# A state-space mixer with channels on partitions, gates computed as in-projection steps, and an out-projection in three split products

### What is the reference?

```python
proj = einsum('bsd,ed->bse', x, in_proj_w)            # gate (8192), hBC (10240), dt (128)
hBC  = silu(causal_conv4(hBC) + conv_b)               # hs (8192), B and C (8 groups x 128 each)
dt   = clip(softplus(dt + dt_bias), 0, 100)
xch  = hs * dt                                        # by head
A_cum  = cumsum(dt * -exp(A_log))                     # within a chunk of 128 tokens
Y_diag = einsum('bzlhn,bzshn,bhzls,bzshp->bzlhp', C, B, exp(segsum(A_dt)), xch)
Y_off  = C . (state before the chunk) * exp(A_cum)    # the state is carried from chunk to chunk
Y = Y_diag + Y_off + hs * D
g = Y * silu(gate)
g = g * rsqrt(mean over the group's 1024 channels (g*g) + 1e-5)
out = (g * norm_w) @ out_proj_w.T
```

### Which lines change?

The diff, cut to its core:

- A unit of work is now a group and a batch (q, 16 in all): 10 own projection steps, then 4 chunks. The weights of a group are loaded and split twice, once for each batch.
- Gates are projection steps with channels on partitions (8 steps of 12 matmuls, output 128 channels x 512 tokens). The steps of unit q+1 stand in the chunks of unit q, two per chunk; those of unit 0 come first of all.
- Y is made transposed (channels on partitions): the diagonal part has the head's inputs as weights (64 columns) and the decay matrix as moving data (128 columns), two heads in the two column halves of the array; the state's part is 8 products of 128x128. g is no longer turned.
- The out-projection has three split products instead of a plain f32 one; the norm's mean square is an add tree on GpSimd and a matmul with a column of ones. exp(A_cum) comes by DMA from a new DRAM tensor.
- The decay difference goes from VectorE to ScalarE (16 Relu per chunk); the product with dt goes from GpSimd to VectorE.

```diff
 # decay_block
-            act.activation(small[:, 1, :, :], ac_tok[:, :, :], ACT.Exp).then_inc(ea_s, 1)
+            act.activation(v[:, :], ac[:, :], ACT.Exp).then_inc(ea_s, 1)
+            for g in range(G):
+                for n in range(2):
+                    sp.dma_start(dr["exp_rows"][g, :, n].rearrange("c t l -> t c l"),
+                                 v[g * GH + n:(g + 1) * GH:2, :].rearrange("t (c l) -> t c l", l=P)).then_inc(row_out, 16)
 # mamba_block, TensorE
-                    for n in range(HALF):
-                        for t in range(KD):
-                            cs = slice(c * P, (c + 1) * P)
-                            last = product(pe, bank[n][:, :], (xh[:, t, cs], xl[:, t, cs]),
-                                           (half(gateh[:, t, :], n), half(gatel[:, t, :], n)), t == 0, t == KD - 1)
+            def step(it, out, b):
+                bs = slice(b * S, (b + 1) * S)
+                pe.wait_ge(w_low, it + 1)
+                for t in range(KD):
+                    last = product(pe, out[:, :], (wh[:, it % 2, chunk(t)], wl[:, it % 2, chunk(t)]),
+                                   (xh[:, t, bs], xl[:, t, bs]), t == 0, t == KD - 1)
+                last.then_inc(proj, 1)
-                    for t in range(GT):
-                        last = pe.transpose(bank[t // 4][:, (t % 4) * P:(t % 4 + 1) * P],
-                                            u2[:, c % 2, t * P:(t + 1) * P], k.ident[:, :])
-                    for t in range(GT):
-                        last = pe.matmul(bank[2][:, :], gT[:, t, :], wout[:, t, :], start=(t == 0), stop=(t == GT - 1))
+                for t in range(GT):                     # finish(q, c)
+                    last = product(pe, out_bank[:, :], (uh[:, t, :], ul[:, t, :]), (woh[:, t, :], wol[:, t, :]),
+                                   t == 0, t == GT - 1)
+                last.then_inc(out_mm, 1)
...
+                for c in range(BT_):
+                    gate(q + 1, 2 * c)
...
+                        pe.wait_ge(st_new, OFFS * q + c)
+                        pe.wait_ge(y_s, BT_ * q + c)
+                        for t in range(GT):
+                            last = pe.matmul(duo[t // 4][:, chunk(t % 4)], state[:, chunk(t)], CTt[:, chunk(c)],
+                                             start=True, stop=True)
+                        last.then_inc(off_mm, 1)
+                    if c < last_chunk:
+                        score(q, c + 1)
+                    gate(q + 1, 2 * c + 1)
+                    pe.wait_ge(mready, BT_ * q + c + 1)
+                    pe.wait_ge(xch_s, BT_ * q + c + 1)
+                    if c:
+                        pe.wait_ge(off_scaled, OFFS * q + c)
+                    for h in range(GH):
+                        t, s = h // 2, h % 2
+                        last = pe.matmul(duo[t // 4][s * HP:(s + 1) * HP, chunk(t % 4)],
+                                         hs[:, c, h * HP:(h + 1) * HP], mix[:, c % 2, h, :], start=True, stop=True)
+                    last.then_inc(diag_mm, 1)
...
+                    if c:
+                        finish(q, c - 1)
 # mamba_block, VectorE, one chunk
+                    high_part(gate_item(q + 1, 2 * c + 2))
+                        for i in range(2):
+                            last = dve.tensor_tensor(ea[:, 4 * i:4 * i + 4, :], tiles(duo[i][:, :]),
+                                                     ea[:, 4 * i:4 * i + 4, :], ALU.mult)
+                        last.then_inc(off_scaled, 1)
+                    high_part(gate_item(q + 1, 2 * c + 3))
+                    dve.wait_ge(diag_mm, n + 1)
+                    for i in range(2):
+                        last = dve.tensor_tensor(uT[:, 4 * i:4 * i + 4, cs], tiles(duo[i][:, :]),
+                                                 uT[:, 4 * i:4 * i + 4, cs], ALU.add)
...
+                    dve.tensor_tensor(uT[:, :, cs], uT[:, :, cs], sgT[:, q % 2, :, cs], ALU.mult).then_inc(g_s, 1)
+                    if c < last_chunk:
+                        times_dt(q, c + 1)
+                        mixed(q, c + 1)
+                    if c:
+                        add(q, c - 1)
+                    dve.tensor_copy(uh[:, :, :], uT[:, :, cs]).then_inc(u_high, 1)
+                    dve.tensor_tensor(ul[:, :, :], uT[:, :, cs], plain(uh[:, :, :]), ALU.subtract).then_inc(u_low, 1)
 # mamba_block, ScalarE, one chunk
+                for h in range(GH):                     # decays(q, c)
+                    last = act.activation(mix[:, n % 2, h, :], mix[:, n % 2, h, :], ACT.Relu,
+                                          bias=small[:, q % 2, AC, c, h:h + 1], scale=-1.0)
+                act.activation(mix[:, n % 2, :, :], mix[:, n % 2, :, :], ACT.Exp, scale=-1.0).then_inc(exped, 1)
```

More of the change, by code:

```diff
@@ L485, in mamba_block, with chunk @@
-        DT_, EA, DEC, EAL, AC = range(5)
+        tiles = lambda ap: ap.rearrange("p (t l) -> p t l", l=P)
         half = lambda ap, n: ap[:, n * 512:(n + 1) * 512]
[L487 to L495, removed]
+        def chunk(c):
+            return slice(c * P, (c + 1) * P)
@@ new lines, in item @@
+            def item(it):
+                if it >= Q * ITEMS:
+                    return
+                q, i = it // ITEMS, it % ITEMS
+                g = q // B
+                if it >= RING:
+                    sp.wait_ge(w_low, it - RING + 1)
+                if i < GT:
+                    n, js = i // 4, chunk(i % 4)
+                    src = dr["w_in"][g, 3 + 2 * n:3 + 2 * n + 4 * (KD - 1) + 1:4, :, js].rearrange("t p c -> p t c")
+                    dst = tiles(ring[:, it % RING, :])
+                else:
+                    i -= GT
+                    src, dst = dr["w_in"][g, i if i < 2 else 2 * (i - 1)], ring[:, it % RING, :]
+                sp.dma_start(dst, src).then_inc(w_in[it % RING], 16)
@@ new lines, in out_weights @@
+            def out_weights(g, t):
+                n = GT * g + t
+                if n >= 2:
+                    sp.wait_ge(wo_low, n - 1)
+                sp.dma_start(wraw[:, t % 2, :], dr["w_out"][g, :, t, :]).then_inc(wo_in[t % 2], 16)
+            for it in range(3):
+                item(it)
+            group_of(0)
+            small_of(0)
+            rows_of(0, 0)
+            for it in range(3, GT + 2):
+                item(it)
+            rows_of(0, 1)
+            out_weights(0, 0)
@@ new lines, in _ @@
+            out_weights(0, 1)
+            for q in range(Q):
+                for n in range(2, CT + 2):
+                    item(own_item(q, n))
+                    if q % B == 0 and n >= CT:
+                        out_weights(q // B, n - CT + 2)
+                exp_rows_of(q, 1)
+                if q % B == 0:
+                    out_weights(q // B, 4)
+                    out_weights(q // B, 5)
+                for c in range(BT_):
+                    item(gate_item(q + 1, 2 * c + 2))
+                    item(gate_item(q + 1, 2 * c + 3))
+                    if c == 1:
+                        if q + 1 < Q:
+                            small_of(q + 1)
+                        if q % B == B - 1 and q + 1 < Q:
+                            group_of(q // B + 1)
+                    if q % B == 0 and c == 0:
+                        out_weights(q // B, 6)
+                        out_weights(q // B, 7)
+                    if q % B == B - 1 and c == last_chunk and q + 1 < Q:
+                        out_weights(q // B + 1, 0)
+                        out_weights(q // B + 1, 1)
+                    if 0 < c < last_chunk:
+                        exp_rows_of(q, c + 1)
+                    rows_of(q + (c + 2) // BT_, (c + 2) % BT_)
@@ new lines, in step, with gate @@
+            def step(it, out, b):
[5 more added lines that the diff above has]
+                last.then_inc(proj, 1)
+            def gate(q, j):
+                if q >= Q:
+                    return
+                if j >= 2:
+                    pe.wait_ge(gate_silu, GT * q + j - 1)
+                elif q:
+                    pe.wait_ge(conv, CT * (q - 1) + 7 + j)
+                step(gate_item(q, j), gate_bank[j % 2], q % B)
@@ new lines, in own, with turn @@
+            def own(q, n):
+                if n < 2:
+                    pe.wait_ge(st_new, OFFS * q)
+                elif n < 4:
+                    pe.wait_ge(gate_silu, GT * q + 5 + n)
+                else:
+                    pe.wait_ge(conv, CT * q + n - 3)
+                step(own_item(q, n), step_bank[n % 4], q % B)
+            def turn(q, m):
+                pe.wait_ge(silu, CT * q + m + 1)
+                if m < 3:
+                    pe.wait_ge(y_s, BT_ * q)
+                else:
+                    pe.wait_ge(hs_moved, hs_s * q + m - 2)
+                src = BTt[:, :] if m == 1 else uT[:, m - 2, :]
+                for c in range(BT_):
+                    last = pe.transpose(duo[m % 2][:, chunk(c)], src[:, chunk(c)], k.ident[:, :])
+                last.then_inc(hs_turned, 1)
```

(207 more changed lines are left out.)

503 lines of the change are left out of this document (182 added, 321 removed).

### Where does the old version spend its time?

The page is one execution under the profiler, slowest core; times in us unless marked ns, Lnnn a source line. Parts: engine busy times, 40 slices in busy tenths (PEclk is TensorE's granted clock), DMA queues, the critical chain, the costliest instruction groups (busy, mean ns, idle before and its releaser), DMA issues. The chain is left out here.

```text
span 3206.9 us, 34319 instructions
## 1 busy us (share of the span) xinstructions
PE 2880.3 (90%) x12676; PEld 2068.6 (65%) x12676; DVE 2059.0 (64%) x3579; ACT 1341.0 (42%) x2272; POOL 1049.7 (33%) x642
## 2 busy tenths in 40 slices
PE   2999999999999999999999998599979999999994
PEld 1766766766766766766766765476457667776673
DVE  2775775775775775775874874432176677776676
ACT  3543443542542542542542543895033333323433
POOL 1354354354354354354354363100031101111102
PEclk7999999999999999999999999799989999999997
DMA  2310311311311311310310311341010000000001
GB/s 83 109 53 37 107 53 37 106 53 37 106 58 39 100 59 37 100 64 32 106 60 31 109 57 34 109 131 42 7 68 1 34 34 33 33 1 33 34 1 43
DMA packets 89078, 181.96 MB, mean 57 GB/s; under 512 B 49992, under 2 KB 51152, under 8 KB 77520
## 3 DMA queue, kind: packets, MB, share of 16 engines
q1 hardware_dynamic: 88912, 179.77, 16.6%
HBM read 174.50 MB, written 5.25 MB: 56 GB/s over the span
## 5 line engine op out<-in xcount | busy, mean ns | idle before, releaser
L582 PE MATMUL mb<-wout,gT 128*128 128x512 f32 x1024 | 469.1, 612 | 18.9 <-ACT gT L677 18.9
L776 DVE SCALAR_TENSOR_TENSOR shared<-mb,cw,shared 128x511 f32<-128x511 f32 (+2 forms) x480 | 359.3, 749 | 134.2 <-ACT shared L650 122.7
L582 PEld LDWEIGHTS mb<-wout,gT 128*128 128x128 f32 x1024 | 195.8, 196 | 247.5 <-issue 225.0
L112 PE MATMUL mb<-xh,in_wh 128*128 128x512 f32 x640 | 269.9, 422 | 38.3 <-POOL in_wl L720 38.3
L788 DVE TENSOR_SCALAR mix<-mix,msmall 128x128 f32<-128x128 f32 x1024 | 268.4, 337 | 0.0
L1296 ACT ACTIVATE sc<-sc,nb 128x256 f32<-128x256 f32 (+1 forms) x256 | 120.2, 470 | 351.5 <-DVE nb L1221 351.5
L650 ACT ACTIVATE shared<-mb,cw 128x512 f32<-128x512 f32 x160 | 124.6, 778 | 340.1 <-PE mb L114 340.0
L114 PE MATMUL mb<-xh,in_wl 128*128 128x512 f32 x640 | 258.2, 403 | 0.0
L113 PE MATMUL mb<-xl,in_wh 128*128 128x512 f32 x640 | 257.5, 402 | 0.0
L689 ACT ACT_TABLE_LOAD x64 | 82.1, 1283 | 410.2 <-DVE u L848 410.0
L1267 POOL TENSOR_TENSOR wl<-wqkv,wh 128x512 fp32r<-128x512 f32 x40 | 50.2, 1287 | 605.8 <-ACT wh L1280 605.8
(11 more groups left out here) (209 smaller groups left out, 6295.1 us busy)
## 6 DMA issues: line engine op xcount, KB each, us to landing
mix<-decay_rows SPq DMA_DIRECT2D x64, 1024.0 KB, 4.7
ring<-in_w_in SPq DMA_DIRECT2D x144, 256.0 KB, 2.9
wout<-in_w_out SPq DMA_DIRECT2D x8, 2048.0 KB, 7.3
wqkv<-in_w_qkv SPq DMA_DIRECT2D x8, 1536.0 KB, 6.5
q<-in_codes SPq DMA_DIRECT2D x14, 768.0 KB, 6.7
am<-in_scales SPq DMA_DIRECT2D x28, 384.0 KB, 4.7
wo<-in_w_o SPq DMA_DIRECT2D x8, 1024.0 KB, 8.6
msmall<-decay_small SPq DMA_DIRECT2D x8, 320.0 KB, 5.3
```

The lines of the kernel that those rows point to most:

```text
L112: pe.matmul(out, lh, rh, start=start, stop=False)
L582: last = pe.matmul(bank[2][:, :], gT[:, t, :], wout[:, t, :], start=(t == 0), stop=(t == GT - 1))
L776: ins = dve.scalar_tensor_tensor(out=tmp[:, n % TMP, a:], in0=bank[n % 4][:, 0:512 - a], scalar=cw[:, i, TAPS - 1 - a:TAPS - a], in1=tmp[: ...
```

### How fast was the old version?

| what | value |
|---|---|
| median of 3 runs | 3201.65 us |
| profiled execution: its time / its span | 3208.6 us / 3206.9 us |
| mean granted TensorE clock | 0.955 |
| TensorE busy | 2880.3 us, 90% |
| VectorE / ScalarE / GpSimd busy | 2059.0 / 1341.0 / 1049.7 us |
| HBM traffic | 56 GB/s over the span |
| out-projection matmuls (L582) | 1024 records, 469.1 us |
| VectorE mask times decay (L799), 128x2048 | 64, mean 3047 ns |
| VectorE evictions with an add (L842), 128x512 | 128, mean 686 ns |
| VectorE decay difference (L788), 128x128 | 1024, mean 337 ns |
| split of weights: GpSimd (L720), 128x512 | mean about 1.3 us |
| TensorE's wait for the first split weights of a group | 38.3 us over 8 groups, longest 18.8 |

### What was predicted before the run?

TensorE bounded the mixer, with VectorE now closing a loop: 240 us a group becomes 212 to 225, saving 120 to 224 us in eight; less 20 and 20 us given back, net 80 to 184, likeliest 110: 3090 us (2990 to 3220).

### Faster or slower?

Slower: a run takes 6.9% more time than it did.

| | before | after |
|---|---|---|
| median | 3204.68 us (4 runs, 3196.78 to 3208.97) | 3426.48 us (4 runs, 3421.45 to 3428.21) |
| ratio | | 1.0693, 95% interval 1.0667 to 1.0718 |
| span of the profiled execution | 3206.9 us | 3426.4 us |
| mean granted TensorE clock | 0.955 | 0.917 |
| TensorE / VectorE / ScalarE / GpSimd busy | 2880.3 / 2059.0 / 1341.0 / 1049.7 us | 2754.2 / 2081.7 / 1575.7 / 1410.3 us |

Rows of slices from the two pages, 80 us each in the kernel before, 86 us after: TensorE before, then TensorE and its granted clock after. After the change the mixer fills slices 2 to 26.

The account below looks back on a forecast made before the run.

Parts of the forecast that it names:

- TensorE bounds the mixer: Mixer of the kernel before: chunk starts follow on TensorE without a gap, 20.5 us from one state product to the next.
- the diagonal part, given 3.5 us: Diagonal part of each chunk: keeps its 32 records and about 3.5 us if the column halves run one after the other.
- A group needs about 222 us of TensorE: One group of the mixer after the change, at about 19 us of TensorE a chunk, where a group took 240 us.
- 225 us were taken without parallel halves and 212 with them: Time assumed per mixer group, by whether the column halves run in parallel: 15 to 28 us saved in each of eight.
- the old 240 us: Spacing of group starts in the kernel before, (1845.7 - 166.1) / 7 us, from which the savings were taken.
- VectorE closes a loop of 19.5 to 20 us with TensorE in every chunk: Each chunk: diagonal, eviction, state, g, dt product, mask, add, split of g, next weights and scaling, 19.5 to 20 us.
- the product with the gate at 2.7: Term g of VectorE's sum for each chunk, put at 2.7 us from a profile row.
- the product with dt at 2: Term of VectorE's sum for each chunk: the product with dt, put at 2 us.
- 20 us for the first unit's gates and 20 us in the last unit: Time given back at the mixer's ends: about 20 us of unhidden gates, 20 us in last chunks that have no gates.
- The strongest way to the other side: VectorE's loop, lengthened by GpSimd and waits for it, reaches 23 us in all 64 chunks: 250 us a group, about 3320 us.

### Why was the prediction wrong?

The forecast was 3090 us (2990 to 3220), faster; measured were 3426.48 us against 3204.68, slower by 222 us.

**The main cause: the order of two VectorE operations in the projection steps.** The changed kernel runs one batch at a time, so a split weight tile serves one step and not two, while VectorE still made the high part of the tile for step n+2 behind the convolution of step n. The chain from the end of step n to the start of step n+2 (eviction, convolution, high part, low part) became somewhat over 5 us beside some 3 us of TensorE work. Making the high part first, with nothing else changed, took the kernel from 3426.5 to 3210.7 us, level with the kernel before. That is 216 of the 222 us, though the forecast gain is missing as well.

**The second cause: the out-projection weights.** Their loads through two staging slots stood in the in-order sync queue ahead of the decay rows and the gate weights, and the last tiles were needed before they were ready. Preparing them two steps earlier, alone, gave 3283.7 us (143 less); leaving their preparation out in seven of the eight groups gave 3276.4 us (150 less). With both moves the kernel took 3056.9 us, 4.5% faster than before, and a group 213.3 us.

Step by step:

- *"TensorE bounds the mixer", and a chunk will need 19 us of it.* Right for the kernel before, and the saving is there: an undisturbed chunk takes 17.0 us where it took 20.5, with TensorE busy in all of it. It is less than 19 mainly because the diagonal part, given 3.5 us or, with parallel halves, less, takes 1.97 us. Putting the heads of one column half behind those of the other made it 3.33 us and the kernel 71 us slower, so the halves do work in parallel.
- *A group needs about 222 us of TensorE; 225 us were taken without parallel halves and 212 with them.* This step failed: a group took 260.4 us. The sum took only savings in the chunks off the old 240 us and so kept the pace of the old projection steps, which ran every 3.24 us without a gap, for a schedule in which each tile of weights covers half the work; two steps now took 8.0 to 8.5 us and not 6.5. From chunk 3 to the next unit's chunk 0 the kernel took about 61.5 us, and 52.6 with the high part first; the same late operation cost another 70 us or so in the chunks, most of it where the state matmul waited for GpSimd. With both causes removed a group took 212.3 to 214.2 us, so the 212 was right for TensorE's work and wrong for the waits.
- *Nothing was charged for preparing the out-projection weights.* This step failed as well: from chunk 0 to chunk 2 the first unit of a group took 17.8 to 20.9 us more than the second in the seven groups whose second unit has gates (in one of them 30.4 + 32.5 against 22.5 + 19.6), and leaving the preparation out in seven groups won 150 us.
- *VectorE closes a loop of 19.5 to 20 us with TensorE in every chunk.* Wrong. Chunks pass at 17.0 to 17.3 us where nothing else waits. Three of the loop's terms were too long: the diagonal part at 3.5 us took 1.97, the product with the gate at 2.7 took 1.22, the product with dt at 2 took 1.22, and with these the same sum gives about 15.8 us, less than TensorE's 17.0. The 2.7 came from a row of 128x1024 products with a mean of 2707 ns; its shortest instruction took 1224 ns, and the long ones ran beside a product of GpSimd (508.38 to 511.30 us on VectorE, 506.39 to 510.22 us on GpSimd), so the row contained that wait. The error made the forecast too slow, the two above made it too fast.
- *20 us for the first unit's gates and 20 us in the last unit.* The first was too small, and one term was missing. The eight gate steps ran from 90.67 to 124.95 us, 34 us, with a wait of 6.20 us for their weights. TensorE's first projection matmul started 8.8 us later than before (90.67 against 81.91 us), since the stage ahead of the mixer now also stores the rows of exp(A_cum), 16 transfers whose issuing keeps the sync queue busy for 11.0 us (from 66.03 us) before the first weights are fetched; the sum had this at nothing. The last 20 us are borne out: the chunks of the last unit, which have no gates, still take 17.5 to 17.8 us (17.8 to 18.3 with both moves). In all some 60 us and not 40 were given back: 222 - 163 = 59 us in the changed kernel, and with both moves eight groups won 213 us, of which 148 came out.
- *The strongest way to the other side: VectorE's loop at 23 us in all 64 chunks, about 3320 us.* It named the waits for GpSimd's split of weights, but put them into the chunks as an even slowing. The loss lay in the projection steps and in the first two chunk spacings of each unit, while the third stayed at 17.0 us.

The clock followed the waits. In the changed kernel's mixer the granted clock was 0.91, against 0.97 before. The diagonal part took 3.68 us behind a wait of 11.74 us, at a granted clock of 0.50 (1.2 GHz, the lower of the clock's two levels), and 1.97 us at 1.00 (2.4 GHz) in the chunk before. With both moves the mean over the mixer is 0.97 again, and the same number of records takes 1604 us and not 1695: of the 370 us won, TensorE's shorter busy time makes 91. The Trainium skill, page "TensorE: Matmul & The Clock Gate", section "Why this matters for your kernels", asks that gaps between bursts of matmuls be kept short, lest the throughput drop; the rows of this paragraph agree.

GpSimd's skip product (699.42 to 704.07 us) took 4.65 us beside VectorE's mask product and the scaling by dt right behind it (698.54 to 702.72 us), and 1.58 us where it was issued ahead of them. The Trainium skill, page "SBUF — State Buffer", section "Summary: rules for kernel authors", says that where VectorE reads two SBUF operands and GpSimd reads SBUF, the second to issue is blocked until the first ends. The rows agree: both VectorE products read two SBUF operands, the skip product was issued behind the first, and it became 3.07 us longer and ended only after the second.

### What carries over to other kernels?

When a loop is cut into smaller units, ask of each double buffer how much of the bounding engine's work now lies between its release and its next use, and compare it with the whole chain that refills it; an operation that feeds the bounding engine goes ahead of work that only drains it. Look also at what stands behind a blocked issue in an in-order queue: eight loads of 256 KB that share two slots cost here about 18 us a group (143 us in eight). A mean taken from a row of VectorE products with two SBUF operands may hold a wait for GpSimd, as the 2707 ns did, so take the shortest of the group beside the mean before a loop is built from it.

### What did the runs show of the hardware that was not expected?

- Plain f32 matmuls of 64 output partitions, in turn in the one column half and the other, overlap: 32 records (16 heads, 128 columns of moving data each) took 1.97 us, and 3.33 us when the heads of a half stood together. Eight products of the full width took 1.79 us. Before the change, with 128 weight columns and 64 moving columns, 32 records took 3.5 us. The Trainium skill, page "TensorE: Matmul & The Clock Gate", section "Part 3: Packing small matmuls — row/col tiling", says that small products in different column groups run at the same time; the rows agree, here for f32 products of 64 columns, and show that the order of issue decides it.
- A long wait of TensorE can be paid twice: 11.74 us of waiting was followed by a diagonal part of 3.68 us for 1.97, and 9.83 us of waiting by 36 split matmuls that took 11.2 us (749.55 to 760.75 us), the first of them at a granted clock of 0.50, where 36 took 8.5 us without a wait ahead of them (769.52 to 778.02 us).
